# Attention in slots of one head pair, with the values two slots behind

**Profiler page.** How to read it: one execution, slowest core, us unless ns; L and a number is a source line. 1 busy time by engine, 2 the same in 40 slices (tenths; PEclk the granted TensorE clock), 3 DMA queues, 4 the chain that set the end, 5 groups by cost and what they waited for, 6 DMA issues and landing times. The chain is left out here.

```text
span 3069.4 us, 37810 instructions
## 1 busy us (share of the span) xinstructions
PE 2481.5 (81%) x11576; PEld 1433.7 (47%) x11577; DVE 1491.4 (49%) x3179; ACT 1082.8 (35%) x1795; POOL 811.3 (26%) x1026
## 2 busy tenths in 40 slices
PE   8999999999688898048898889799997506999990
PEld 4666656666545777023333333333332503666650
DVE  4444444544531333728677578568781511222226
ACT  3333333333212121221666566566666101111112
POOL 2234323333352333140201310420202162222112
PEclk9999999999599999565999899899999557999995
DMA  8930000000220222325032031122100421111114
GB/s 214 174 4 0 0 0 0 0 0 0 74 76 34 85 87 88 111 86 70 29 70 42 28 70 26 23 75 39 22 1 1 167 84 61 45 45 46 45 45 165
DMA packets 136142, 171.30 MB, mean 56 GB/s; under 512 B 37976, under 2 KB 107960, under 8 KB 136056
## 3 DMA queue, kind: packets, MB, share of 16 engines
q1 hardware_dynamic: 123000, 134.48, 20.1%
q0 software_dynamic: 13056, 35.73, 3.3%
HBM read 92.24 MB, written 78.00 MB: 55 GB/s over the span
## 5 line engine op out<-in xcount | busy, mean ns | idle before, releaser
L1948 DVE TENSOR_REDUCE at_M<-at_MRING 128x1 f32<-128x512 f32 x1024 | 636.0, 682 | 282.7 <-PE at_MRING L2152 281.5
L2059 ACT ACTIVATE at_PB<-at_RING 128x1024 f32<-128x1024 f32 x512 | 495.7, 1022 | 155.8 <-PE at_RING L2165 152.5
L2152 PE MATMUL at_MRING<-at_KS,at_QS 48*128 48x512 f32 x1024 | 349.6, 458 | 81.7 <-DVE at_M L1948 59.0
L2181 PE MATMUL at_PO<-at_PB,at_VS 128*17 128x512 f32 x2048 | 275.6, 610 | 0.2
L2165 PE MATMUL at_RING<-at_QS,at_KS 49*128 49x512 f32 x1024 | 242.9, 471 | 25.5 <-ACT at_HI L2020 16.7
L2152 PEld LDWEIGHTS at_MRING<-at_KS,at_QS 48*128 48x128 f32 x1024 | 153.7, 198 | 214.3 <-DVE at_M L1948 179.8
L1319 ACT ACTIVATE ex_SG<-ex_PGA 128x176 f32<-128x176 f32 (+1 forms) x146 | 66.7, 457 | 527.7 <-PE ex_PGA L1369 527.7
L1342 DVE TENSOR_TENSOR ex_HH<-ex_SG,ex_PUP 128x176 f32<-128x176 f32 (+1 forms) x146 | 74.8, 512 | 364.7 <-PE ex_PUP L1369 364.7
L1369 PE MATMUL ex_PGA<-moe_WU,ex_XT 128*128 x584 | 203.3, 471 | 18.1 <-issue 10.5
L1409 PE MATMUL ex_PY<-moe_WD,ex_HT 128*128 (+1 forms) x864 | 211.2, 381 | 0.0
L2165 PEld LDWEIGHTS at_RING<-at_QS,at_KS 49*128 49x128 f32 x1024 | 98.6, 188 | 226.9 <-ACT at_PB L2059 115.7
(11 more groups left out here) (258 smaller groups left out, 3969.5 us busy)
## 6 DMA issues: line engine op xcount, KB each, us to landing
ex_XG<-routed_rows SPq DMA_DIRECT2D x160, 128.5 KB, 2.1
routed_rows<-mb_EMPTY SPq DMA_DIRECT2D x80, 256.0 KB, 8.7
cb_GY<-expert_rows SPq DMA_DIRECT2D x32, 512.0 KB, 5.0
at_QS<-qk_rows SPq DMA_DIRECT2D x96, 128.0 KB, 5.3
at_KS<-qk_rows SPq DMA_DIRECT2D x96, 128.0 KB, 8.5
qk_rows<-at_HI SPq DMA_DIRECT2D x16, 512.0 KB
qk_rows<-at_LO SPq DMA_DIRECT2D x16, 512.0 KB
moe_WU<-in_up SPq DMA_DIRECT2D x8, 1024.0 KB
```

Source lines behind the costliest of these rows:

```text
L1948: V.tensor_reduce(M2[q % 2][:, 2 * pair + e, qt, half:half + 1], MRING[u % NM][:, :], AX.X, ALU.max).then_inc(m_read, 1)
L2059: A.activation(PB[(s * 2 + pair) % PBUF][:, :], take("S", s, pair)[:, :], ACT.Exp, scale=SCALE).then_inc(ring_read, 1)
L2152: T.matmul(mput("M", w, e)[:, :], QS[rows, 2 * quad + pair, qt * P:(qt + 1) * P], KS[rows, 2 * quad + pair, half * GROUP:(half + 1) * GROU ...
L2181: ins = T.matmul(PO[32 * j:32 * j + VW, :], VS[b % 2][:, kt, head * VW:(head + 1) * VW], PB[(s * 2 + j // 2) % PBUF][:, j % 2 * GROUP:(j % ...
```

**Starting point.**

| what | value |
|---|---|
| median of 3 runs | 3073.94 us (3073.39 to 3074.57) |
| profiled execution | 3071.34 us, span 3069.4 us |
| mean granted TensorE clock over the span | 0.897 |
| TensorE matmul busy (PE) | 2481.5 us, 81% |
| TensorE weight load busy (PEld) | 1433.7 us, 47% |
| VectorE busy (DVE) | 1491.4 us, 49% |
| ScalarE busy (ACT) | 1082.8 us, 35% |
| GpSimd busy (POOL) | 811.3 us, 26% |
| from 1500 to 1600 us, inside the attention: PE / DVE / ACT busy | 90.68 / 71.19 / 63.73 us of 100, granted clock 1.00 |

**Task.**

```python
q = (x @ wq + bq).reshape(b, t, h, hd).transpose(0, 2, 1, 3)   # 16 heads of 16
k = (x @ wk + bk).reshape(b, t, h, hd).transpose(0, 2, 1, 3)
v = (x @ wv + bv).reshape(b, t, h, hd).transpose(0, 2, 1, 3)
scores = jnp.einsum('bhqd,bhkd->bhqk', q, k) * SCALE
probs = jax.nn.softmax(scores, axis=-1)
attn = jnp.einsum('bhqk,bhkd->bhqd', probs, v)
attn = attn.transpose(0, 2, 1, 3).reshape(b, t, d)
return attn @ wo + bo
...
x = x + layernorm(attention(layernorm(x)))
```

**Patch.** The unit of the pipeline becomes a slot: one pair of heads, 128 keys, 512 queries, half of a step. In each slot TensorE issues the scores of the slot, the values of the slot two before (two heads instead of four), one pair of maxima, and at most about one unit of other work. On every sixteenth slot, where the accumulator of the values is taken over anew, the values come last. The projections of queries and keys (`F`) are split in two halves of 256 columns. The maxima run 44 pairs ahead instead of 40. The maxima are kept in another order of heads, the writing of the shift no longer waits for its own end, and the output bias and the last normalisation are placed later in GpSimd's and VectorE's order.

```diff
-            for s in range(STEPS + TAIL):
-                if s < STEPS:
-                    for pair in range(2):
-                        scores(s, pair)
-                        w = MLEAD + 2 * s + pair
-                        if w < MTILES * BATCH * QUADS:
-                            maxima(w)
-                if 0 < s <= STEPS:
-                    with_values(s - 1)
-                for name in extra_units(s):
-                    unit(name)
+            for p in range(SLOTS_ALL + TAIL):
+                if p < SLOTS_ALL:
+                    scores(p)
+                at = p - VLAG
+                turn = at % OSLOTS < 1
+                if 0 <= at < SLOTS_ALL and not turn:
+                    with_values(at)
+                if p + MLEAD < MTILES * BATCH * QUADS:
+                    maxima(p + MLEAD)
+                for name in extra_units(p):
+                    unit(name)
+                if 0 <= at < SLOTS_ALL and turn:
+                    with_values(at)
...
-                for j in range(4):
+                for e in range(2):
+                    j = 2 * pair + e
                     head = quad * 4 + j
                     ins = T.matmul(PO[32 * j:32 * j + VW, :],
                                    VS[b % 2][:, kt, head * VW:(head + 1) * VW],
-                                   PB[(s * 2 + j // 2) % PBUF][:, j % 2 * GROUP:(j % 2 + 1) * GROUP],
-                                   start=(kt == 0),
-                                   stop=(kt == AT - 1))
+                                   PB[p % PBUF][:, e * GROUP:(e + 1) * GROUP],
+                                   start=(kt == 0), stop=(kt == AT - 1))
                 ins.then_inc(pv_done, 1)
...
                     for k in range(KD):
-                        ins = T.matmul(bank[:, 0:GROUP], (WQ, WK)[n][:, k, m * P:(m + 1) * P],
-                                       HT[:, k, :], start=(k == 0), stop=(k == KD - 1))
+                        ins = T.matmul(bank[:, 0:256], (WQ, WK)[n][:, k, m * P:(m + 1) * P],
+                                       HT[:, k, x * 256:(x + 1) * 256], start=(k == 0), stop=(k == KD - 1))
...
-MLEAD = MTILES + 8
+MLEAD = MTILES + 12
+VLAG = 2
...
+        for g, at in ((0, r - 12), (1, r - 50)):
+            if at in (0, 2):
+                found += [("T", b + 1, g, at // 2)]
+            if 4 <= at < 20 and at % 2 == 0:
+                f = (at - 4) // 2
+                found += [("F", b + 1, g, f // 4, f // 2 % 2, f % 2)]
+            if 20 <= at < 28 and at % 2 == 0:
+                found += [("V", b + 1, g, (at - 20) // 2)]
```

More of the change, by code:

```diff
@@ L1618, with extra_units @@
 SROW = 3 * AH_DIM
-QSTEPS = HALVES * AT
-BSTEPS = QUADS * QSTEPS
-STEPS = BATCH * BSTEPS
+QSLOTS = 2 * HALVES * AT
+BSLOTS = QUADS * QSLOTS
+SLOTS_ALL = BATCH * BSLOTS
+OSLOTS = 2 * AT
 MTILES = 2 * AT * HALVES
-MLEAD = MTILES + 8
-TAIL = 12
-def extra_units(s):
+MLEAD = MTILES + 12
+VLAG = 2
+TAIL = 24
+def extra_units(p):
     found = []
-    b, r = divmod(s, BSTEPS)
-    q, k = divmod(s + 4, QSTEPS)
+    b, r = divmod(p, BSLOTS)
+    q, k = divmod(p + 9, QSLOTS)
     if k == 0 and 0 < q < BATCH * QUADS:
         found += [("SH", q)]
-    if 9 <= s <= STEPS + 1 and s % AT == 1:
-        n = s // AT - 1
-        found += [("OT", n // HALVES, n % HALVES)]
+    n, k = divmod(p - VLAG - 1, OSLOTS)
+    if k == 0 and 0 < n <= BATCH * QUADS * HALVES:
+        found += [("OT", (n - 1) // HALVES, (n - 1) % HALVES)]
     if b + 1 < BATCH:
[L1639 to L1652, removed]
+        for g, at in ((0, r - 12), (1, r - 50)):
[6 more added lines that the diff above has]
+                found += [("V", b + 1, g, (at - 20) // 2)]
+    if b < BATCH:
+        if r in (118, 120, 122, 124):
+            found += [("AT", b, (r - 118) // 2)]
+        if r in (121, 123, 125, 127):
+            found += [("Y", b, (r - 121) // 2)]
+    if b:
+        if r in (7, 11, 15, 19):
+            found += [("AT", b - 1, GT + (r - 7) // 4)]
+        if r in (9, 13, 17, 21):
+            found += [("Y", b - 1, GT + (r - 9) // 4)]
     return found
@@ L1685, in attention_stage @@
         VS = [sb(f"VS{n}", [P, AT, AH_HEADS * VW]) for n in range(2)]
-        M2 = [sb(f"M2{n}", [P, 4, AT, HALVES]) for n in range(2)]
+        M2 = [sb(f"M2{n}", [P, 2, 2, AT, HALVES]) for n in range(2)]
         MP = [sb(f"MP{n}", [P, 4 * AT]) for n in range(2)]
@@ L1733, in attention_stage @@
             ring += [("T", 0, g, k) for k in range(KD)]
-            ring += [("F", 0, g, n, k) for n in range(2) for k in range(KD)]
+            ring += [("F", 0, g, n, k, x) for n in range(2) for k in range(KD) for x in range(2)]
             ring += [("V", 0, g, c) for c in range(GT)]
@@ L1737, in attention_stage @@
         ring += [("SH", 0)]
-        for s in range(STEPS + TAIL):
-            if s < STEPS:
-                ring += [("S", s, pair) for pair in range(2)]
-                mring += [("M", w, e) for w in range(MLEAD + 2 * s, MLEAD + 2 * s + 2)
-                          for e in range(2) if w < MTILES * BATCH * QUADS]
-            for name in extra_units(s):
+        for p in range(SLOTS_ALL + TAIL):
+            if p < SLOTS_ALL:
+                ring += [("S", p)]
+            if p + MLEAD < MTILES * BATCH * QUADS:
+                mring += [("M", p + MLEAD, e) for e in range(2)]
+            for name in extra_units(p):
                 (mring if name[0] == "OT" else ring).append(name)
@@ L1770, in keep_qk @@
                 sp.wait_ge(lo_ready, (n_th + 1) * 2 * KD)
-                sp.wait_ge(ring_read, seat["F", b, g, 1, KD - 1] + 1)
+                sp.wait_ge(ring_read, seat["F", b, g, 1, KD - 1, 1] + 1)
                 cols = slice(g * GROUP, (g + 1) * GROUP)
@@ L1782, in fill_slice @@
                 if b:
-                    last = (b - 1) * BSTEPS + (quad + 1) * QSTEPS - 1
-                    sp.wait_ge(ring_read, seat["S", last, 1] + 1)
+                    last = (b - 1) * BSLOTS + (quad + 1) * QSLOTS - 1
+                    sp.wait_ge(ring_read, seat["S", last] + 1)
                 else:
@@ L1799, in place_shift @@
                 sp.wait_ge(ring_read, seat["SH", q] + 1)
-                sp.dma_start(shift_rows[q % 2].rearrange("c e t x -> (c e t) x"),
+                quad = q % QUADS
+                sp.dma_start(shift_rows[q % 2].rearrange("e c t x -> (e c t) x"),
                              SHF[q % 2][:, :].bitcast(F32)).then_inc(sh_out, 16)
                 sp.wait_ge(sh_out, 16 * (q + 1))
-                quad = q % QUADS
+                if q >= 1:
+                    sp.wait_ge(sh_in, 32 * q)
                 for e in range(2):
@@ L1806, in place_shift @@
                     sp.dma_start(QS[at:at + 1, 2 * quad:2 * quad + 2, :].bitcast(F32),
-                                 shift_rows[q % 2, :, e, :, :].rearrange("c t x -> c (t x)")
+                                 shift_rows[q % 2, e, :, :, :].rearrange("c t x -> c (t x)")
                                  .unsqueeze(0)).then_inc(sh_in, 16)
-                sp.wait_ge(sh_in, 32 * (q + 1))
             keep_qk(0, 0)
@@ L1832, in _ @@
                 sp.wait_ge(slice_in[quad], 16 * SLICE_DMAS * BATCH)
+            sp.wait_ge(sh_in, 32 * BATCH * QUADS)
         @block.gpsimd
@@ L1864, in low_parts @@
                     for k in range(KD):
-                        g_.wait_ge(ring_read, seat["F", b, g, n, k] + 1)
+                        g_.wait_ge(ring_read, seat["F", b, g, n, k, 1] + 1)
                         G.tensor_tensor(LO[n][:, k, :], F[n][:, k, :],
@@ L1896, in _ @@
                 value_bias(0, g)
-            for b in range(BATCH):
+            for b in range(BATCH + 1):
                 more = b + 1 < BATCH
@@ L1901, in _ @@
                 if b:
+                    output_bias(b - 1, 0)
+                    add_x(b - 1, 0)
+                if more:
+                    low_parts(b + 1, 0)
+                if b:
                     output_bias(b - 1, 1)
+                if more:
+                    value_bias(b + 1, 0)
+                    normed_x(b + 1, 1)
+                if b:
                     add_x(b - 1, 1)
                 if more:
-                    low_parts(b + 1, 0)
-                    value_bias(b + 1, 0)
-                    normed_x(b + 1, 1)
                     low_parts(b + 1, 1)
                     value_bias(b + 1, 1)
[L1910 to L1913, removed]
             g_.wait_ge(x_done, BATCH * HALVES)
@@ L1947, in maxima @@
                     v.wait_ge(m_full, u + 1)
-                    V.tensor_reduce(M2[q % 2][:, 2 * pair + e, qt, half:half + 1],
+                    V.tensor_reduce(M2[q % 2][:, e, pair, qt, half:half + 1],
                                     MRING[u % NM][:, :], AX.X, ALU.max).then_inc(m_read, 1)
@@ L1954, in maxima @@
                     V.tensor_reduce(MP[q % 2][:, :],
-                                    M2[q % 2][:, :, :, :].rearrange("p j t h -> p (j t) h"),
```

(63 more changed lines are left out.)

**Outcome.** The kernel now needs 3.9% more time.

The changed kernel took 3192.85 us (3189.69 to 3194.44) against 3073.66 us of the kernel before: a ratio of 1.0386, 95% interval 1.0368 to 1.0404, 119 us slower. The profiled execution took 3192.3 us, its span is 3190.3 us.

A forecast was written before the change was run, and what follows sets the result against it. TensorE's order of work was taken to bound the attention: 512 slots cost 20 to 120 us more, smaller units return about 20 us of waits, net about 50 us more, giving 3125 us, range 3050 to 3190.

The forecast's parts named there:

- a burst lasts as long as one head's two passes: Attention values: two heads per slot still take 0.90 to 0.98 us, twice per step, adding 0.8 to 0.95 us.
- spreading the maxima: Attention maxima: spread over slots, they lose most of TensorE's wait for VectorE, saving up to 0.8 us per step.
- a plain slot: Attention pipeline on TensorE: one slot takes 1.5 to 1.7 us, or 3.0 to 3.4 per two against 2.92.
- The sum: Attention slot: 0.35 to 0.42 us scores up to values, 0.92 values, 0.25 to 0.33 maxima.
- the other units: Other work between attention steps: 0.79 us above the plain step, mostly TensorE's own work, which stays.
- about 20 us of waits: Other work in the attention: smaller units should return about 20 us of TensorE's waits.
- the 50 us forecast: Whole kernel: net about 50 us more, 3125 us, with chance 0.70 of being slower.

**Why the kernel became slower, and where the prediction was right and wrong.**

The main cause: the values of two heads hold TensorE as long as those of four. The value matmuls of one step before, or of one slot after, are issued together as one burst. Four heads, each in its own 32 output columns, took 0.98 us per step before; after, two heads take 0.97 us, twice per step. TensorE's time in the values rose from 275.6 to 533.2 us. With the four heads put back together alone, the changed kernel took 3065.66 us instead of 3192.85 us; with the split alone added to the kernel before, 3172.19 us instead of 3074.34 us; and with twice as many value matmuls in the same bursts, 3198.58 us, nearly as long as the changed kernel.

The Trainium skill's page "TensorEngine Tiling (Array Packing)", section "Theoretical Speedup", gives a theoretical speedup of up to 4 times for a small dimension of at most 32, and its section "Key Properties" says that "Tiles operate independently". This case agrees: filling four column groups instead of two added 540.5 - 533.2 = 7.3 us over 512 bursts.

Point by point:

- The prediction said that a burst lasts as long as one head's two passes, so that two heads would take 0.90 to 0.98 us. Right: 0.97 us.
- It said that spreading the maxima would remove TensorE's wait for VectorE. Right: over the pipeline that wait before the maxima fell from 58.6 to 10.0 us, and two plain slots (slots without another unit) with their two bursts cost 3.26 us, not the 2.92 us of a plain step before plus 0.97 us.
- It took a plain slot as 1.5 to 1.7 us, about 1.6 in the middle; it is 1.63. Over 512 slots the middle gives 819 us, the measurement 835 us: about 15 us too little. The sum had 0.92 us for the burst, which took 0.97 us.
- It said that the other units (projections, transposes and the like) add 0.79 us to a mean step, that most of this is TensorE's own work, which stays, and that smaller units would return about 20 us of waits. This is the step that failed, and it failed on the work and not on the waits. From the first scores to the start of the last values the pipeline grew from 916.9 us (1440.47 to 2357.4) to 1031.8 us (1446.51 to 2478.3). Less 256 steps of 2.92 us, or 512 slots of 1.63 us, the rest took 169 us before and 197 us after: 28 us more instead of 20 us less. Yet the waits did go. Before, TensorE waited 21.0 us ahead of the scores (25.5 us less the 4.5 us ahead of the first) and 10.7 us ahead of the transposes of `H`; after, it waited for neither. So it is TensorE's own work that did not stay. The prediction did not ask what a unit's new neighbours are. Before, a unit followed the values; after, it stands between maxima and scores, and both take longer for it. With the pair of maxima issued ahead of the values, so that units follow the values again, the changed kernel's pipeline took 984.3 us (1442.70 to 2427.0) and the rest about 150 us: the 20 us less that the prediction had named. The 169 us also hold what a lower clock cost the kernel before: from 1600 to 1700 us and from 1900 to 2000 us, with TensorE busy for 86 and 83 of 100 us, the granted clock was 0.89 and 0.91 on the mean, between the levels of 1.2 GHz (0.50) and 2.4 GHz (1.00); the changed kernel, busy for 99, had 1.00 in both. No run separates that cost.
- It had nothing for the start: the first scores came 6 us later. Four more pairs of maxima ahead are eight reductions of 0.62 us, 5 us; but over the four runs with this lead the start lies between 1442.70 and 1446.51 us, so only a part can be put down to them.

The rows behind the waits, from 1440 to 2490 us, before (maxima, scores, transposes of `H`) and then the transposes after; the rows of the maxima and scores after stand further down:

```profile
L2152 PE MATMUL at_MRING<-at_KS,at_QS 48*128 48x512 f32 x944 | 302.0, 429 | 62.2 <-DVE at_M L1948 58.6
L2165 PE MATMUL at_RING<-at_QS,at_KS 49*128 49x512 f32 x1024 | 242.9, 471 | 25.5 <-ACT at_HI L2020 16.7 <-DMA at_QS<-shift_rows 4.5 <-ACT at_PB L2059 2.9
L2099 PE MATMUL at_RING<-at_IDENT,at_H 128*128 128x128 f32 x48 | 9.8, 334 | 10.7 <-POOL at_H L1855 10.7
```

```profile
L2110 PE MATMUL at_RING<-at_IDENT,at_H 128*128 128x128 f32 x48 | 7.9, 286 | 0.0
```

These make up the miss: about 15 + 48 + 6 us beyond the 50 us forecast give 119 us.

The second cause is where the units stand. With the pair of maxima issued ahead of the slot's values, so that units follow the values as they did before, the changed kernel took 3144.25 us, 48.6 us less. The values did not move (533.2 and 532.8 us), but scores and maxima did. TensorE's groups from 1440 to 2490 us, first of the changed kernel, then with the units behind the values:

```profile
L2163 PE MATMUL at_MRING<-at_KS,at_QS 48*128 48x512 f32 x941 | 249.9, 495 | 10.0 <-DVE at_M L1958 10.0
L2176 PE MATMUL at_RING<-at_QS,at_KS 49*128 49x512 f32 x1024 | 230.8, 444 | 3.8 <-DMA at_QS<-shift_rows 3.8
```

```profile
L2176 PE MATMUL at_RING<-at_QS,at_KS 49*128 49x512 f32 x1024 | 257.5, 499 | 4.1 <-DMA at_QS<-shift_rows 3.8
L2163 PE MATMUL at_MRING<-at_KS,at_QS 48*128 48x512 f32 x936 | 190.8, 397 | 1.9 <-DVE at_M L1958 1.9
```

249.9 + 230.8 = 480.7 us became 190.8 + 257.5 = 448.3 us, 32 us less (some 3 us of it are five maxima more from before the first scores), and the wait for VectorE fell by 8 us. What a pair of scores or maxima costs goes by the matmuls on its two sides. The two have nearly the same form (49*128 and 48*128 in the rows); the values (128*17) and the units (128*128) have another. With its like on both sides a pair took 0.24 us (1853.60 to 1853.84 us in the kernel with four heads together), with another form on one side 0.33 us, with another form on both sides 0.43 us. A unit between maxima and scores puts two pairs from 0.33 to 0.43 us; over some 190 units that gives about 38 us, an estimate from these rows, and behind the values it costs neither. That the change of form is the reason is argued from these times. The Trainium skill's page "TensorEngine Tiling (Array Packing)", section "Key Properties", says that changing the tiling mode drains the TensorE; the 0.24, 0.33 and 0.43 us agree with it, though no run here isolates the drain itself.

The halved projections cost a little as well: 96 passes of 256 columns took 27.1 us where 48 of 512 took 23.8 us for the queries, and 27.1 against 23.2 us for the keys, 7 us together, with the units ahead of the scores or behind the values alike.

So the sum of the loss, in the order of the runs: 98 us for the split, 28 us less (3172.19 to 3144.25) for slots, lag and smaller units on top of it, and 49 us for placing the units between maxima and scores. The order matters for such a sum: with the four heads together, the rest of the change ends 9 us below the kernel before (3065.66 against 3074.34 us).

**What to carry to other kernels.**

Before a group of matmuls that share the array by columns is cut in two, ask what fills the columns that the cut leaves empty: here two column groups held TensorE for 0.97 us and four for 0.98 us, so half the heads cost the whole time. A wait of 0.31 us in each step on the bounding engine can be a cheaper thing to have than the work that is done to remove it. When units move, count the changes of form on both sides of each, not only the unit's own time.

**What the runs showed of the hardware that was not expected.**

- Doubling the value matmuls from 2048 to 4096 passes raised TensorE's time in them by 1.4% (533.2 to 540.5 us), and the kernel's by 6 us.
- Cutting a product of 512 moving columns into two of 256 raised TensorE's time in it by 14 to 17% (23.8 to 27.1 us and 23.2 to 27.1 us).
- A pair of 512-column maxima or scores took 0.24 us between two pairs of nearly its own form, 0.33 us with another form on one side and 0.43 us with another on both; across some 190 units, exchanging two neighbours was worth 48.6 us, 1.5% of the whole kernel.
